# Graph layer on one core: the norm stage's order and split, and the places of the binning steps of edge group 0

**Profile.** How to read it: one execution, slowest core, us unless ns; L and a number is a source line. 1 busy time by engine, 2 the same in 40 slices (tenths; PEclk the granted TensorE clock), 3 DMA queues, 4 the chain that set the end, 5 groups by cost and what they waited for, 6 DMA issues and landing times. The chain is left out here.

```text
span 2455.5 us, 39205 instructions
## 1 busy us (share of the span) xinstructions
PE 2100.7 (86%) x11850; PEld 1796.0 (73%) x11851; DVE 1567.8 (64%) x2845; ACT 1074.1 (44%) x3171; POOL 1503.6 (61%) x1293
## 2 busy tenths in 40 slices
PE   4678668999899889989998999899999883888880
PEld 2356557888788778878887888788888783666660
DVE  6787558866786788578758875877444459233326
ACT  2331025556455545655555555555666420222220
POOL 1000268877777777688778877867777530676760
PEclk8898889999999999999999999999999856999995
DMA  5422372223222322233232223222333420566658
GB/s 194 161 81 71 109 234 77 85 86 95 78 82 86 93 76 83 85 89 86 85 88 85 84 87 91 78 85 84 91 101 101 120 99 0 167 186 181 186 163 313
DMA packets 157053, 271.50 MB, mean 111 GB/s; under 512 B 27730, under 2 KB 104513, under 8 KB 156770
## 3 DMA queue, kind: packets, MB, share of 16 engines
q0 software_dynamic: 59584, 161.78, 22.0%
q1 hardware_dynamic: 84534, 91.92, 12.1%
q10 hardware_dynamic: 12780, 15.84, 1.8%
HBM read 224.64 MB, written 45.76 MB: 110 GB/s over the span
## 5 line engine op out<-in xcount | busy, mean ns | idle before, releaser
L1087 POOL DMA_INDIRECT edge_G<-xn_scratch,edge_row_i x1029 | 1220.7, 1186 | 371.4 <-issue 272.5
L1148 ACT ACTIVATE edge_weighted<-edge_hots,bins_scale 128x128 f32<-128x128 bf16 x2401 | 738.4, 391 | 51.5 <-DVE edge_row_hots L1176 51.5
L1116 PE MATMUL edge_op<-edge_win,edge_A 128*128 128x256 f32 x2744 | 654.0, 381 | 0.0
L1116 PEld LDWEIGHTS edge_op<-edge_win,edge_A 128*128 128x128 f32 x2744 | 526.4, 192 | 73.2
L1112 PE MATMUL edge_op<-edge_G,edge_weighted 128*128 128x256 f32 x2058 | 513.2, 386 | 69.7 <-DMA edge_G<-xn_scratch,edge_row_i 57.1
L1139 ACT COPY edge_A<-edge_ap 128x512 f32<-128x512 f32 x343 | 200.9, 586 | 680.1 <-PE edge_ap L1103 680.1
L1112 PEld LDWEIGHTS edge_op<-edge_G,edge_weighted 128*128 128x128 f32 x2058 | 367.9, 192 | 117.4 <-issue 55.0
L1171 DVE TENSOR_TENSOR edge_hots<-bins_iota128b,bins_recb 128x1024 bf16<-128x1024 bf16 x343 | 236.6, 690 | 331.2 <-PE edge_ap L1103 324.2
L1103 PE MATMUL edge_ap<-edge_weighted,edge_row_hots 128*128 128x128 f32 x2744 | 363.3, 275 | 23.1 <-DMA edge_win<-xn_scratch 13.5
L1103 PEld LDWEIGHTS edge_ap<-edge_weighted,edge_row_hots 128*128 128x128 f32 x2744 | 341.7, 192 | 41.2 <-DMA edge_win<-xn_scratch 13.9
L1176 DVE TENSOR_TENSOR edge_row_hots<-all_iota,bins_recd 128x512 f32<-128x512 f32 x343 | 235.2, 686 | 0.0
(11 more groups left out here) (245 smaller groups left out, 1907.8 us busy)
## 6 DMA issues: line engine op xcount, KB each, us to landing
exp_w1x<-in_w SPq DMA_DIRECT2D x105, 256.0 KB
edge_G<-xn_scratch,edge_row_i POOLq DMA_INDIRECT x1029, 3.0
ln_xin<-in_x SPq DMA_DIRECT2D x12, 512.0 KB, 5.1
xn_scratch<-ln_xnb ACTq DMA_DIRECT2D x12, 512.0 KB, 5.7
xnT_scratch<-ln_xT SPq DMA_DIRECT2D x12, 512.0 KB, 6.8
mix_xg<-xn_scratch SPq DMA_DIRECT2D x12, 512.0 KB, 3.9
mix_ek<-xnT_scratch SPq DMA_DIRECT2D x12, 512.0 KB, 4.5
mix_xg<-in_x SPq DMA_DIRECT2D x12, 512.0 KB, 4.0
```

What stands on the lines that cost most here:

```text
L1087: pool.indirect_dma_start(out=G[:, row_buffer(b), i, :], out_offset=None, in_=xn_dram, in_offset=bass.IndirectOffsetOnAxis(ap=row_i[:, b * ...
L1116: last = nc.tensor.matmul(op[j][:, :], A[:, j, i, :], win[:, q % 2 * DN + i, :], start=False, stop=i == DN - 1)
L1148: last = nc.scalar.activation(weighted[:, buf, i, :], hots[:, b % 2, i // 2, :, i % 2], ACT.Copy, scale=scale[:, b, i:i + 1])
```

**Old kernel.**

| | us |
|---|---|
| time, median of 3 (lowest, highest) | 2460.25 (2447.17, 2464.95) |
| the profiled execution: its time | 2457.84 |
| its span | 2455.5 |
| busy over the span: PE, PEld | 2100.7, 1796.0 |
| DVE, ACT, POOL | 1567.8, 1074.1, 1503.6 |
| L432 DVE, one bf16 product of a binning step | 0.574 mean |
| last mix pass ends, edge stage starts (timeline) | about 332 |

**Computes.**

```python
xn = layernorm(x)                                  # x: 6250 nodes x 256, f32
msgs = edge_weight[:, None] * xn[src]              # 200000 edges, sorted by dst
gnn = segment_sum(msgs, dst, 6250)
query = xn @ W_qk[0] + b_qk[0]; key = xn @ W_qk[1] + b_qk[1]; value = xn @ W_v + b_v
lam = softmax(key, over nodes).T @ value           # 256 x 256
bn = batchnorm(lam) * gamma + beta                 # per row of lam
h = x + gnn + query @ bn
t = layernorm(h)
y = t + sum over 2 of 8 experts of share * (gelu(t @ w1[e] + b1[e]) @ w2[e] + b2[e])
out = h + y
```

**Patch.** In the norm stage VectorE measures group g + 1 right after normalising group g and before the maxima and the binning pieces, and it normalises two of the four tiles of a group; ScalarE normalises the other two as x * rstd + shift, where `shift` is a new small product on VectorE. Loads and turns also wait for ScalarE's part. In the mix stage the steps of edge group 0 are placed anew: 8 to 35 in the sums (one a unit, two at u = 5, 10 and 15), 36 to 41 in the chain, 42 to 48 in the last mix pass, where TensorE does its share one group later.

```diff
     with Stage(nc, "ln") as st:
+        shift = st.sb("shift", [P, XB, GT])
...
                     if g >= XB:
                         sp.wait_ge(xn_done, g - XB + 1)
+                        sp.wait_ge(xn_act, g - XB + 1)
...
# VectorE
-                for g in range(NG + 1):
+                def measure(g):
                     ...   bn_stats, bn_aggr of group g, then var_done
-                    if g >= LAG:
-                        greatest(g - LAG)
-                    for what, k in PIECES.get(g, []):
-                        ...
-                    dve.wait_ge(std_done, g + 1)
-                    nc.vector.reciprocal(rstd[:r, j, 0:n], std[:r, j, 0:n]).then_inc(rstd_done, 1)
-                    dve.wait_ge(rstd_done, g + 1)
-                    ...
-                    for s in range(n):
-                        last = nc.vector.tensor_scalar(xnb[:r, j, s, :], xin[:r, j, s, :], mv[:r, j, s, 0:1],
-                            rstd[:r, j, s:s + 1], ALU.subtract, ALU.mult)
-                    last.then_inc(xn_done, 1)
+                measure(0)
+                for g in range(NG + 1):
+                    dve.wait_ge(std_done, g + 1)
+                    if g >= XB:
+                        dve.wait_ge(xn_act, g - XB + 1)
+                    nc.vector.reciprocal(rstd[:r, j, 0:n], std[:r, j, 0:n]).then_inc(rstd_done, 1)
+                    dve.wait_ge(rstd_done, g + 1)
+                    nc.vector.scalar_tensor_tensor(shift[:r, j, 0:n], mv[:r, j, 0:n, 0], -1.0, rstd[:r, j, 0:n],
+                                                   ALU.mult, ALU.mult).then_inc(shift_done, 1)
+                    ...
+                    for s in range(min(n, DVE_ROWS)):
+                        last = nc.vector.tensor_scalar(
+                            xnb[:r, j, s, :], xin[:r, j, s, :], mv[:r, j, s, 0:1],
+                            rstd[:r, j, s:s + 1], ALU.subtract, ALU.mult)
+                    last.then_inc(xn_done, 1)
+                    if g < NG:
+                        measure(g + 1)
+                    if g >= LAG:
+                        greatest(g - LAG)
+                    for what, k in PIECES.get(g, []):
+                        ...
# TensorE, turn(g)
                     pe.wait_ge(xn_done, g + 1)
+                    pe.wait_ge(xn_act, g + 1)
# ScalarE
+                def rest(g):
+                    act.wait_ge(shift_done, g + 1)
+                    ...
+                    for s in range(DVE_ROWS, n):
+                        last = nc.scalar.activation(xnb[:r, j, s, :], xin[:r, j, s, :], ACT.Identity,
+                                                    bias=shift[:r, j, s:s + 1], scale=rstd[:r, j, s:s + 1])
+                    ...   then xn_act
                 for g in range(NG + 1):
+                    rest(g)
                     act.wait_ge(xn_done, g + 1)
+                    act.wait_ge(xn_act, g + 1)
# mix stage: where the binning steps of edge group 0 stand
-        IN_SUMS = {u: [FIRST + u] if u < 20 else [] for u in range(U)}
-        IN_CHAIN = [[FIRST + 20, FIRST + 21], [FIRST + 22], [FIRST + 23], [FIRST + 24, FIRST + 25]]
-        left = list(range(FIRST + 26, NB))
-        IN_MIX = {g: left[2 * g:2 * g + 2] for g in range(NG + 1)}
+        order = list(range(FIRST, NB))
+        IN_SUMS = {u: [order.pop(0) for _ in range(2 if u in (5, 10, 15) else 1)] for u in range(U)}
+        IN_CHAIN = [[order.pop(0) for _ in range(k)] for k in (1, 2, 1, 2)]
+        IN_MIX = {g: order[g:g + 1] for g in range(NG + 1)}
...
# TensorE, sums (the same order of instructions, written otherwise)
                 for u in range(U):
+                    if u > 0:
+                        for n in IN_SUMS[u - 1]:
+                            bins.pe_share(pe, 0, n)
                     accumulate(u)
                     if u + 2 < U:
                         turn(u + 2)
-                    for n in IN_SUMS[u]:
-                        bins.pe_share(pe, 0, n)
+                for n in IN_SUMS[U - 1]:
+                    bins.pe_share(pe, 0, n)
# TensorE, last mix pass
                     last.then_inc(mixed, 1)
-                    for n in IN_MIX[g]:
-                        bins.pe_share(pe, 0, n)
+                    if g > 0:
+                        for n in IN_MIX[g - 1]:
+                            bins.pe_share(pe, 0, n)
```

More of the change, by code:

```diff
@@ L471, in norm_stage @@
     XB, TB = 3, 2
+    DVE_ROWS = 2
     with Stage(nc, "ln") as st:
@@ L493, in norm_stage @@
         stats_done = st.sem("stats_done")
+        shift_done = st.sem("shift_done")
+        xn_act = st.sem("xn_act")
         var_done = st.sem("var_done")
@@ L564, in _ @@
                     last.then_inc(var_done, 1)
+                measure(0)
+                for g in range(NG + 1):
+                    n, r, j = len(ROWS[g]), ROWS[g][0], g % XB
+                    dve.wait_ge(std_done, g + 1)
[5 more added lines that the diff above has]
+                                                   ALU.mult, ALU.mult).then_inc(shift_done, 1)
+                    if g >= XB:
+                        dve.wait_ge(xn_out[j], 16 * (g // XB))
+                        dve.wait_ge(turned, g - XB + 1)
+                    for s in range(min(n, DVE_ROWS)):
[5 more added lines that the diff above has]
+                        measure(g + 1)
                     if g >= LAG:
@@ L571, in _ @@
                             bins.dve_share(dve, 0, k)
-                    dve.wait_ge(std_done, g + 1)
-                    nc.vector.reciprocal(rstd[:r, j, 0:n], std[:r, j, 0:n]).then_inc(rstd_done, 1)
-                    dve.wait_ge(rstd_done, g + 1)
-                    if g >= XB:
-                        dve.wait_ge(xn_out[j], 16 * (g // XB))
-                        dve.wait_ge(turned, g - XB + 1)
-                    for s in range(n):
-                        last = nc.vector.tensor_scalar(
-                            xnb[:r, j, s, :], xin[:r, j, s, :], mv[:r, j, s, 0:1],
-                            rstd[:r, j, s:s + 1], ALU.subtract, ALU.mult)
-                    last.then_inc(xn_done, 1)
                 for g in range(NG + 1 - LAG, NG + 1):
@@ L648, in turn_out @@
                     last.then_inc(evacuated, 1)
+                def rest(g):
+                    n, r, j = len(ROWS[g]), ROWS[g][0], g % XB
+                    act.wait_ge(shift_done, g + 1)
+                    if g >= XB:
+                        act.wait_ge(turned, g - XB + 1)
+                        act.wait_ge(xn_out[j], 16 * (g // XB))
+                    for s in range(DVE_ROWS, n):
+                        last = nc.scalar.activation(xnb[:r, j, s, :], xin[:r, j, s, :], ACT.Identity,
+                                                    bias=shift[:r, j, s:s + 1], scale=rstd[:r, j, s:s + 1])
+                    if n > DVE_ROWS:
+                        last.then_inc(xn_act, 1)
+                    else:
+                        act.sem_inc(xn_act, 1)
                 root(0)
                 for g in range(NG + 1):
+                    rest(g)
                     act.wait_ge(xn_done, g + 1)
+                    act.wait_ge(xn_act, g + 1)
                     src = xnb[:, g % XB, :, :] if g < NG else xnb[:TAIL, g % XB, 0, :]
@@ L862, in _ @@
                     last.then_inc(mixed, 1)
-                    for n in IN_MIX[g]:
-                        bins.pe_share(pe, 0, n)
+                    if g > 0:
+                        for n in IN_MIX[g - 1]:
+                            bins.pe_share(pe, 0, n)
+                assert not IN_MIX[NG]
             @block.scalar
```

**Predicted.** The prediction took VectorE's ordering of work in the first 332 us to bound the change, all on the path: -25 + 12 - 3 - 32 = -48 us, 2412 from 2460 us, range 2394 to 2434 in 8 of 10 cases.

**After the run.** New time over old: 0.9765, so faster.

| | before | after |
|---|---|---|
| time, median (lowest, highest) in us | 2455.07 (2447.17, 2464.95), 4 runs | 2397.74 (2393.69, 2402.03), 4 runs |
| the profiled execution's span | 2455.5 | 2394.6 |
| ratio of the times, 95% interval | | 0.9765 (0.9733 to 0.9797) |

The change makes the kernel 57.3 us faster; 48 us were forecast (2412 us), and 2397.74 lies in the stated range of 2394 to 2434. The time of before is here the median of four runs, with one more than the 2460.25 us stated ahead of the prediction.

What follows compares the result with a forecast made beforehand.

Steps and rivals of the forecast that it cites:

- Norm stage: Norm stage: normalising first removes VectorE's wait for the keys, 2.4 us a group over ten groups, minus 25 us with the tail.
- Loads, stores and start-up give some back: Norm stage: loads, stores and start-up return part of the gain, which is taken as 2.4 us a group.
- the tail: End of the norm stage: a shorter tail, included in the minus 25 us without a size of its own.
- The half given to ScalarE: Norm stage: half of the 1.38 us of normalising goes to ScalarE, a small product comes in, about 0.5 us more gained.
- Sums: Sums of the mix stage: eight more binning steps, about 18 us of VectorE work against 5.3 us idle, plus 12 us.
- Chain: Chain of the mix stage: about one step less of VectorE work between its links, minus 3 us.
- Last mix pass: Last mix pass: four periods between additions fall from 12.26 to 4.29 us, minus 32 us.
- The rival: Norm stage held by loads and stores, sums cost the mix pass's gain, lower edge-stage clock: near 2470 us; slower by over 1%: 0.03.

**Why the prediction was right in its direction and too small.**

**The main cause.** VectorE stood waiting for keys in the norm stage. It took the maxima of a group's keys three groups behind, but normalised each group last in its turn, so that the keys it wanted next were made only after it had come to ask for them: 33.8 us of waiting in twelve waits. With the change it normalises first in its turn and so asks almost a whole turn later; 2.2 us of waiting remain and the stage ends at 96.94 us and not at 134.46. With this order alone, and none of the work given to ScalarE, it ended at 101.70; with the old order kept and only the distance of the maxima raised from three groups to four it ended at 102.65, and the kernel took 2403.56 us where the same kernel with three took 2436.68. So it is the wait that the order takes away; with the distance alone changed, loads and stores start from the same place in VectorE's turn as before. The other share of the gain is the new places of the binning steps, which alone gave 19.6 us (ratio 0.9906, interval 0.9878 to 0.9933). The new places were not needed for it: with the norm stage changed and the steps left in their old places, moving only TensorE's share of them behind the next group's products in the last mix pass took the kernel from 2419.48 to 2398.91 us, as fast as the change itself.

**Norm stage: -25 us forecast, -37.5 measured. This is the term that was mis-sized.** The mechanism was named rightly: VectorE waits for the keys (2.61 us in one group, about 3.0 us idle a group), and normalising first removes the wait. Two steps of the sizing failed. The first is "Loads, stores and start-up give some back": 3.0 us of idle time and 0.5 us from the split make 3.5 us a group, and for this give-back it was cut to 2.4, 11 us less over ten groups. None of it was seen: the transfers rose from 146 to 224 GB/s in the stage's main stretch, and VectorE was idle there for 1.45 us in 59.31. That stretch, from the first list work to the start of the last binning piece, fell from 90.90 to 59.31 us: 23.5 us of it is idle time and 8.1 us is work, some of which moved ahead of it. The second is the tail, which was counted as about 1 us. Before, the last group was normalised only behind the last binning piece, with its keys and maxima still to follow; from that piece's start to the mix stage it took 13.62 us before, with 5.7 us of waiting for keys, and 7.26 after, with none. The sum of VectorE's waits for this one line, 33.8 us, would have been the better first estimate of what the order gives: alone it gave 32.6.

**The half given to ScalarE.** It was put at about 0.5 us a group. It brought 4.8 us of the stage once the order was new (the end of the stage went from 101.70 to 96.94 us), which is that size over ten groups. In the old order it brought only 1.6 us (134.28 to 132.67), with the wait for the keys grown from 33.4 to 38.2 us: time taken from an engine that waits for others turns into more waiting.

**Sums: +12 forecast, +12.1 measured.** Eight more steps put 16.8 us on VectorE, and the last units, which had none, took up the rest. The forecast of about 18 us of work less 5.3 us of idle time was read from the right rows.

**Chain: -3 forecast, -2.7 measured.** It holds six binning steps before and after, but the last of the new six has no work for VectorE, whose busy time there fell from 20.5 to 17.2 us.

**Last mix pass: -32 forecast, -31.4 measured.** The periods were read from the same pass with and without binning, 12.26 and 4.29 us a group, and came out so (4.1 and 4.4 us after). What sets them was not read as well. A period without binning was put down to loads and buffers, but TensorE's products of one group fill 3.62 of its 4.29 us, and TensorE's waits for loads add about 0.5 (3.8 us in seven periods). For the long periods the forecast gave no cause beyond the binning in them, and the binning's work was not their price. With the steps left in the pass and only TensorE's share of them moved behind the next group's products, four periods took 27.02 us instead of 47.63, with the same 27 us of VectorE work in them. The old pass was a row: addition, VectorE's step, TensorE's share (18.9 us of waiting for VectorE in four periods), the next products, the next addition. It also ran those products slower: the mean granted clock of the four periods was 0.79, a mix of the levels 1.2 and 2.4 GHz, and one group's products took 4.15 to 5.49 us; with the row broken it was 1.00, the full 2.4 GHz, and they took 3.62. In the 20.6 us both stand: TensorE's waits for VectorE fell by 12.9 us (18.9 to 6.0) and its busy time by 8.6 (28.68 to 20.11), and no run takes one away without the other. The Trainium skill, "Perfetto Trace Analysis", section "Matmul Optimizations", says that the matmul engine scales its power with utilisation, so matmuls should run back to back. The trace agrees in the granted clock: 0.79 with 18.9 us of waits and 1.00 with 6.0.

**The rival.** The way to a slower kernel, about 2470 us, needed loads and stores to hold the norm stage, the sums to cost what the pass gives back, and a slower clock behind. None came: the norm stage became 37.5 us shorter, the sums cost 12.1 us where the pass gave 31.4, and the stages behind took 2126.2 us before and 2124.8 after.

**What stays open.** That the two repairs of order (the maxima four groups behind, TensorE's share a group later) would together be as fast as the change or faster was not tried.

**What to carry to other kernels.**

When an engine works on a pipeline and serves it too, list all its waits on one line over the whole stage, tail included, and take their sum as a first estimate of what asking one turn later gains (33.8 us of waits here, 32.6 us gained by the order); a constant for the distance may do what a new order does. Before moving work out of a slow stretch, compare the busy time of each engine with its length: VectorE's 27 and TensorE's 29 busy us in 47.6 say that the two take turns, and that the row of dependences is the cost; an engine's share put one group later may remove it in place. Taking work off an engine that waits gains little until the wait is gone.

**What the runs showed of the hardware.**

VectorE's normalising of two tiles takes 0.73 us, but 3.65 us where GpSimd's subtraction runs beside it. In the timeline after:

```profile
57.36 3.20 POOL L233 TENSOR_TENSOR bins_RH<-bins_RH,bins_w2b 128x1596 f32<-128x1596 f32 x1 [12.19 <-ACT bins_w2b L224]
57.38 3.65 DVE L587 TENSOR_SCALAR ln_xnb<-ln_xin,ln_mv,ln_rstd 128x256 f32<-128x256 f32 x2
...
65.90 0.74 DVE L587 TENSOR_SCALAR ln_xnb<-ln_xin,ln_mv,ln_rstd 128x256 f32<-128x256 f32 x2
```

The other subtraction of GpSimd did the same (3.67 us at 41.65 us). ScalarE's two tiles beside it took 1.09 us, as in the other groups. The Trainium skill, "SBUF — State Buffer", section "SBUF: two separate sides", says that VectorE and GpSimd share a pair of ports as an exclusive lock, which VectorE needs for instructions in a mode with two ports or with two inputs from SBUF, and that one then blocks for the other's whole instruction. The trace agrees: VectorE's two tiles last 2.9 us longer than usual, nearly GpSimd's 3.20, and only in the two groups where they meet it. Before the change the same two subtractions fell on list and binning work (L268, 3.87 us and 0.99 after; L374, 4.86 us for two, which take 1.85 after), so this cost moved and did not grow.
